# Four buffers of tile rows, and a shorter first load, in the sparse experts of layer 0

### Which function is being tuned?

```python
# L0_ffn, 64 experts: W1 [8, 8, 128, 256], W2 [8, 8, 256, 128]
...
TOP_K_L1, TOP_K_L2 = (2, 2)
...
# for each token: y = sum over its 4 experts of gate * (act(x @ W1 + b1) @ W2 + b2)
```

### Which lines change?

Tile rows get four buffers of eight tiles: loads 0 and 1 of each four go into `sp_g` (tiles 0 to 7 and 8 to 15 of it), loads 2 and 3 into `sp_x`. A load waits for the eight tiles four loads back. The first load is split, two tiles and then six, each with a semaphore. Four loads are issued ahead of the loop, in place of two, and the loop issues the rest. GpSimd clears `sp_g` only when 48 tiles have been turned, which frees it for the gathers. Two semaphores of layers 2 and 3 now go on counting in earlier ones, which leaves the number of semaphores about as before.

```diff
+FIRST = 2
...
-        oct_loaded = [sem(f"oct_loaded{j}") for j in range(2)]
+        oct_loaded = [sem(f"oct_loaded{j}") for j in range(4)]
+        first_loaded = sem("first_loaded")
...
+        def oct_rows(r):
+            return sp_g[:, 8 * (r % 2):8 * (r % 2) + 8, :] if r % 4 < 2 else sp_x[:, r % 2]
...
-            def load_oct(r):
-                if r >= 2:
-                    sp.wait_ge(S["sp_t"], 8 * (r - 2) + 8)
-                sp.dma_start(sp_x[0:CAP, r % 2, 0:min(OCT, TILES - r * OCT), :], tile_rows(xs_d, r * OCT, min(r * OCT + OCT, TILES))
-                             ).then_inc(oct_loaded[r % 2], 16)
+            def load_oct(r, first, count, loaded):
+                if r >= 4:
+                    sp.wait_ge(S["sp_t"], 8 * (r - 4) + 8)
+                at = r * OCT + first
+                sp.dma_start(oct_rows(r)[0:CAP, first:first + count, :], tile_rows(xs_d, at, at + count)).then_inc(loaded, 16)
...
                     sp.wait_ge(S["sp_scattered"], (4 * (NT - 1) + 1) * 16)
-                    for r in range(2):
-                        load_oct(r)
+                    load_oct(0, 0, FIRST, first_loaded)
+                    load_oct(0, FIRST, OCT - FIRST, oct_loaded[0])
+                    for r in range(1, 4):
+                        load_oct(r, 0, OCT, oct_loaded[r])
                     for r in range(QUADS):
...
-                        if r % 2 == 1 and OCT * (r // 2 + 2) < TILES:
-                            load_oct(r // 2 + 2)
+                        if r % 2 == 1 and OCT * (r // 2 + 4) < TILES:
+                            load_oct(r // 2 + 4, 0, OCT, oct_loaded[r // 2 % 4])
                         store_quad(r)
...
             def turn_tile(i):
-                if i % 8 == 0:
-                    pe.wait_ge(oct_loaded[i // 8 % 2], 16 * (i // 16 + 1))
+                if i == 0:
+                    pe.wait_ge(first_loaded, 16)
+                elif i == FIRST or i > 0 and i % 8 == 0:
+                    pe.wait_ge(oct_loaded[i // 8 % 4], 16 * (i // 32 + 1))
                 wait(pe, S["sp_xTr"], i - 1)
-                nc.tensor.transpose(ps[:, 4 + i % 2, 0:CAP], sp_x[0:CAP, i // 8 % 2, i % 8, :],
+                nc.tensor.transpose(ps[:, 4 + i % 2, 0:CAP], oct_rows(i // 8)[0:CAP, i % 8, :],
                                     const("ident")[0:CAP, 0:CAP]).then_inc(S["sp_t"], 1)
...
+            pool.wait_ge(S["sp_t"], 6 * OCT)
             nc.gpsimd.memset(sp_g[:, :, :], 0.0).then_inc(S["pool_ready"], 1)
```

More of the change, by code:

```diff
@@ L282, in tower @@
         bn_std bn_ready
-        a2_qkv a2_in a2_prod a2_rin a2_rin_i a2_rin_o a2_ri a2_ksplit a2_vsplit a2_perm a2_prod2 a2_einp a2_ks a2_qk a2_A a2_vw a2_vs a2_vse a2_t a2_acc a2_r
-        a3_lam a3_lnlam a3_dec a3_zero a3_kcum a3_den a3_scores a3_y a3_out a3_z
+        a2_qkv a2_in a2_prod a2_rin a2_rin_i a2_rin_o a2_ri a2_ksplit a2_vsplit a2_prod2 a2_einp a2_ks a2_qk a2_A a2_vw a2_vs a2_vse a2_t a2_acc a2_r
+        a3_lam a3_lnlam a3_dec a3_kcum a3_den a3_scores a3_y a3_out a3_z
         stored
@@ L904, in _ @@
             pe.wait_ge(S["a2_ksplit"], 2)
-            pe.wait_ge(S["a2_perm"], 1)
+            pe.wait_ge(S["a2_perm"], BASE["a2_perm"] + 1)
             shifted(0, 1, xr).then_inc(S["a2_ks"], 1)
@@ L1235, in _ @@
                     act.wait_ge(S["a3_vT"], BASE["a3_vT"] + 1)
-                    act.wait_ge(S["a3_zero"], 1)
+                    act.wait_ge(S["a3_zero"], BASE["a3_zero"] + 1)
                     for c in range(2):
```

### What does the profiler show before the change?

The page is one execution under the profiler, slowest core; times in us unless marked ns, Lnnn a source line. Parts: engine busy times, 40 slices in busy tenths (PEclk is TensorE's granted clock), DMA queues, the critical chain, the costliest instruction groups (busy, mean ns, idle before and its releaser), DMA issues.

```text
span 506.6 us, 8843 instructions
## 1 busy us (share of the span) xinstructions
PE 448.8 (89%) x3011; PEld 378.2 (75%) x3011; DVE 305.5 (60%) x832; ACT 229.2 (45%) x540; POOL 83.8 (17%) x92
## 2 busy tenths in 40 slices
PE   2659999899988999997989998898999998878997
PEld 1447997589888899895767968776799966556776
DVE  2759965856534444665425737865566637466787
ACT  2264423156455556561555652224665545262322
POOL 1100001175000472570010001061000010020000
PEclk9779978799999999998999996898999999999999
DMA  7840005157389995461002530000134110001663
GB/s 267 309 169 3 2 1 213 48 176 262 117 335 411 410 348 173 132 177 49 0 1 87 167 125 1 0 1 0 46 125 142 32 33 1 1 0 53 179 180 94
DMA packets 29224, 61.71 MB, mean 122 GB/s; under 512 B 3632, under 2 KB 10272, under 8 KB 29056
## 3 DMA queue, kind: packets, MB, share of 16 engines
q1 hardware_dynamic: 26816, 54.73, 31.8%
q0 software_dynamic: 2368, 6.46, 3.9%
HBM read 51.26 MB, written 9.92 MB: 121 GB/s over the span
## 4 chain that ended last, share of the span: by engine, by line
PE 69%; DVE 14%; DMA 9%; ACT 5%; issue 2%; SPq 1%; POOL 0%; DVEq 0%
PE ps L470 66%; DMA sp_x<-xs 6%; DMA cst<-in_consts 2%; ACT lnv L995 2%; DMA w_sb<-in_w 1%; PE ps L767 1%; DVE sp_acc L1683 1%; DVE xn L1289 1%; ACT rstd L995 1%; DVE t L1319 1%; ACT t L995 1%; PE ps L525 1%; PE ps L550 1%; PE ps L632 1%; DVE gb L1648 1%
## 5 line engine op out<-in xcount | busy, mean ns | idle before, releaser
L470 PE MATMUL ps<-xr,wr 128*128 128x260 f32 x700 | 150.9, 336 | 2.1 <-DVE tb L1644 1.6
L470 PEld LDWEIGHTS ps<-xr,wr 128*128 128x128 f32 x700 | 110.7, 194 | 18.3 <-issue 3.6
L470 PE MATMUL ps<-gb,w_sb 128*128 128x260 f32 x384 | 116.4, 387 | 0.9 <-DVE gb L1648 0.5
L995 ACT ACTIVATE ab<-ps,w_sb 128x260 f32<-128x260 f32 x160 | 75.6, 477 | 55.4 <-PE ps L470 55.0
L1648 DVE TENSOR_TENSOR gb<-ab,cb 128x260 f32<-128x260 f32 x160 | 68.5, 430 | 52.8 <-ACT ab L995 42.3
L470 PEld LDWEIGHTS ps<-gb,w_sb 128*128 128x128 f32 x384 | 59.4, 190 | 5.2 <-DVE gb L1648 4.9
L995 ACT ACTIVATE sp_hT<-ps,sp_w 128x128 f32<-128x128 f32 x128 | 39.9, 363 | 34.9 <-PE ps L470 34.9
L470 PE MATMUL ps<-sp_xT,sp_w 128*128 128x128 f32 x256 | 39.2, 276 | 0.4 <-DVE sp_xT L1662 0.4
L470 PE MATMUL ps<-sp_w,sp_hT 128*128 128x128 f32 x256 | 39.3, 276 | 0.1
L1669 DVE COPY sp_y<-ps 128x128 f32<-128x128 f32 x64 | 18.7, 292 | 33.3 <-PE ps L470 33.3
L470 PE MATMUL ps<-cst 128*128 128x252 f32 x136 | 37.7, 412 | 0.7 <-DVE t L1821 0.6
(11 more groups left out here) (311 smaller groups left out, 661.1 us busy)
## 6 DMA issues: line engine op xcount, KB each, us to landing
sp_w<-in_w SPq DMA_DIRECT2D x24, 528.0 KB, 8.2
cb<-gate_rows SPq DMA_DIRECT2D x40, 260.0 KB, 3.5
w_sb<-in_w SPq DMA_DIRECT2D x24, 257.0 KB, 3.5
w_sb<-in_w SPq DMA_DIRECT2D x8, 514.0 KB, 3.3
xs<-cb SPq DMA_DIRECT2D x1, 4096.0 KB, 13.4
sp_x<-xs SPq DMA_DIRECT2D x8, 512.0 KB, 8.5
ys<-sp_y SPq DMA_DIRECT2D x16, 256.0 KB, 6.7
w_sb<-in_w SPq DMA_DIRECT2D x16, 192.0 KB, 2.4
```

Source lines behind the costliest of these rows:

```text
L470: return nc.tensor.matmul(o, lhsT, rhs, start=start, stop=stop, **kw)
L995: return nc.scalar.activation(o, i, f, **kw)
```

### How long did it take before?

| what | value |
|---|---|
| time, median of 3 | 508.36 us (507.95 to 521.43) |
| profiled execution, its own time | 508.93 us |
| its span | 506.6 us |
| TensorE busy, share of the span | 448.8 us, 89% |
| VectorE, ScalarE, GpSimd busy | 305.5, 229.2, 83.8 us |
| mean granted TensorE clock | 0.949 |
| share of the chain that ended last: TensorE, VectorE, DMA | 69%, 14%, 9% |

### What was predicted before the run?

The prediction took TensorE to bound the sparse stage, with nearly all other loss a wait for tile rows. Sum: 508.36 - 5.8 - 0.1 = 502.5 us, plus 0.3 us for new waits: 502.8 us, range 500.3 to 506.0.

### Faster or slower?

New time over old: 1.0085, so slower.

The changed kernel takes 512.21 us (511.96 to 513.32) against 508.19 us for the kernel before in the same measurement: the ratio is 1.0085, with a 95% interval of 1.0065 to 1.0105. It is slower by almost 1%, where about 1% faster was forecast. The profiled execution took 511.96 us, its span is 510.0 us (before: 506.6). The ratios leave out executions that ran in a slower state from start to end, such as one of the kernel before at 521.43 us; the medians hold them all.

The account below looks back on a forecast made before the run.

Parts of the forecast that it names:

- the 5.8 us in which TensorE waited for tile rows: Sparse stage: four waits, the longest 2.2 us, expected gone from the second group of eight on with four buffers.
- the empty stretch from 130 to 140 us: DMA engines carry only 60 GB/s there; four buffers were to put 1 MB more into it.
- the short first load: Start of the sparse stage: buys almost nothing, at most 0.2 us, as the first tile waits behind earlier matmuls.
- the term for new waits: Sparse stage: 0.3 us added, since a faster stage asks the full DMA engines for the same bytes in less time.
- this lead: Tile-row loads in the sparse stage: four buffers give every later load some 24 us, where two give about 8 us.
- the way to a slower kernel that the prediction named: Sparse stage: 13 later stores and weight pairs each 0.5 us late, 6.5 us, ending at 509.0 us; no own chance given.

### Why was the prediction wrong?

**What it had right.** It said that four buffers take away the 5.8 us in which TensorE waited for tile rows; they do, no such wait is left. It said that 1 MB more would move in the empty stretch from 130 to 140 us; the DMA rate there went from 60 to 179 GB/s, 1.2 MB more. It gave the short first load next to nothing; with that load whole again the kernel had a ratio to the kernel before of 1.0062 (1.0028 to 1.0096), and the sparse stage, from the first to the last copy of a result, took 72.0 us against 72.4 us (69.9 us in the kernel before).

**The step that failed** is the term for new waits: 0.3 us, as the DMA engines would have the same bytes to move, 1 MB of them earlier, in a little less time. The new waits were 7.4 us, and 1.7 us more went mostly to the lower clock after the longest of them. The step counted the bytes that fit into the empty stretch, which are loads 2 and 3 of the eight (numbers 0 to 7). But the change brings every later load forward as well, by 16 to 20 us; the prediction named this lead as a gain and gave it no price. Those loads fall where the DMA engines are full, at 383 to 407 GB/s from 150 to 180 us, and there a load that comes early takes the place of something that is due sooner. The two last loads, of the spill tiles, were issued at 155 and 166 us, though the first of their tiles is turned only near 188 us. What was due sooner were stores of results, which must land within some 8 us to free a buffer (two groups of four tiles at 1.0 us a tile): one took 15.1 us, and VectorE stood 11.0 us in all for such stores, with TensorE behind it.

**Main cause, shown.** The loss comes from the early start of the two loads of spill tiles. With these two alone put back to their late places, and four buffers kept, the wait for stores fell from 11.0 to 3.0 us and the stage from 72.4 to 67.2 us, under the 69.9 us of the kernel before. The whole kernel took 508.75 us (503.17 to 516.90) where the kernel before took 511.36 us on that chip, ratio 0.986 (0.9761 to 0.9959): faster, by how much is unclear. So the early start of 1 MB, 16 to 19 us ahead of the late places, costs 5.2 us of stage and turns a gain of 2.7 us into a loss of 2.5 us. Each stage is of one trace; the four traces that have both loads early, in their short pieces and in SyncE's queue, lie between 72.0 and 72.5 us.

**Neither the store's place in a turn of the loop, nor the one short buffer.** Issuing each store ahead of the load of its turn changed nothing: 72.3 us of stage, 12.3 us of waits for stores. A fourth result buffer took TensorE's wait behind the stores from 7.4 to 0.4 us, and TensorE then waited 7.0 us for weights; the kernel took 514.36 us, ratio 1.0048 (1.0013 to 1.0083). While the engines were full, room at one place handed the wait to the next. This is the way to a slower kernel that the prediction named, full engines that only hand the wait on; it had the mechanism and put it aside. Its price for it, 6.5 us, was nearer to the truth than the 0.3 us in the sum, though it had 13 delays of 0.5 us each and there were four waits for stores, of 1.1 to 6.0 us.

**How the two loads do it is split, and in part open.** They move in 1,024 pieces of 512 bytes each, and in the changed kernel the issue that follows one stands over 6 us. With the same bytes in pieces of eight rows that is gone, but the stage is still 70.9 us: 1.5 of the 5.2 us. With the two loads as early, but in GpSimd's queue, the stage was 69.2 us: 2.0 of the 5.2 us are left with no shared queue, and VectorE still waited 10.7 us for stores. The Trainium skill, Trainium Kernel Development and Optimization, Key Constraints, says that DMAs issued from SyncE, ScalarE and GpSimd run on the same 16 DMA engines and interleave, so that several issuers save issue time only. By that rule another queue gives the stores no bandwidth, and the trace agrees in this: the longest store issue went from 6,466 to 380 ns, the wait for stores only from 11.0 to 10.7 us. The stage was nevertheless 3.2 us shorter, as these waits were more and shorter: TensorE waited 5.3 in place of 7.4 us, never over 2.1 us, and its clock did not fall. What made them shorter isn't settled, as GpSimd's spill weights also started later, at 170.3 and not at 167.7 us. So that the early start costs the 5.2 us is shown; how much of it is the bytes and how much the shared queue is not.

**What stays open.** The stage explains 2.5 of the 3.4 us between the spans. About 1 us was lost before the stage began, 0.9 us of it in TensorE's wait for the input patches at the start of the kernel, in code that the change doesn't touch. Other variants of the changed kernel began the stage up to 1.5 us later still, and none as early as the kernel before; whether the change has a part in this is not shown.

### What carries over to other kernels?

Where the DMA engines are full, as here, a deeper buffer is a choice of what comes first: a load moved ahead of its need delayed the stores and weights that were due sooner. Look in the trace for the stretch where the engines are idle, move just as many bytes into it as fit, and leave later loads at the latest place that still hides them. And list the deadline of every other transfer in that stretch, stores that free a buffer among them (here some 8 us), before giving one of them more lead.

### What was not expected of the hardware?

An issue on SyncE wasn't always short: behind a load of 1,024 pieces of 512 bytes, issued while the DMA engines were full, the next issue stood 6.1 and 6.5 us when it was a store, and 7.4 us when, with the order turned, it was a load of weights. Behind the same bytes in pieces of eight rows a store's issue took 380 ns at most. The short pieces alone don't do it: with the two loads at their late places, and the engines as full (a DMA share of 1.04 and 1.03 from 170 to 190 us), no issue of a store took over 541 ns; there the next issue came some 3.6 us behind the load, and no loads of weights were issued on SyncE any more.

A wait of 4.9 us of TensorE was followed by matmuls at its lower clock, 2.08 us for eight that take 0.89 us otherwise, which made the wait 1.7 us dearer than it looked. The length of the one wait doesn't settle it: in the run with the late loads a wait of 2.2 us was followed by a mean granted clock of 0.73 from 160 to 165 us, while in the kernel before a wait of 2.2 us at 156 us was followed by 1.00 throughout.
